# Token loop of a state-space scan: four fill banks, one pair of drive banks, and another place for the drive in TensorE's step

**Profile.** The page is one execution under the profiler, slowest core; times in us unless marked ns, Lnnn a source line. Parts: engine busy times, 40 slices in busy tenths (PEclk is TensorE's granted clock), DMA queues, the critical chain, the costliest instruction groups (busy, mean ns, idle before and its releaser), DMA issues.

```text
span 2374.3 us, 41887 instructions
## 1 busy us (share of the span) xinstructions
PE 2000.9 (84%) x15732; PEld 1256.1 (53%) x15732; DVE 1441.7 (61%) x3752; ACT 890.6 (38%) x1506; POOL 214.1 (9%) x215
## 2 busy tenths in 40 slices
PE   2699986778875777899998639999999999879996
PEld 1467763455553454567776324444444444337775
DVE  5844446666566455422334729999999999943332
ACT  1344432333432333343332544444444444223331
POOL 0310000100000000000001410100101001000000
PEclk9899996878988778899999855555555555569998
DMA  6000002222002122100001451121111121200000
GB/s 252 0 1 0 0 28 60 49 56 43 2 0 58 39 59 58 48 1 0 0 0 38 120 112 41 39 46 43 42 43 40 44 44 43 78 27 1 0 0 18
DMA packets 172382, 93.31 MB, mean 39 GB/s; under 512 B 89312, under 2 KB 166032, under 8 KB 171408
## 3 DMA queue, kind: packets, MB, share of 16 engines
q1 hardware_dynamic: 171432, 91.08, 15.6%
q10 hardware_dynamic: 816, 0.39, 0.1%
HBM read 68.09 MB, written 22.96 MB: 38 GB/s over the span
## 4 chain that ended last, share of the span: by engine, by line
PE 46%; issue 32%; DVE 14%; DMA 3%; ACT 2%; POOL 2%; SPq 1%; POOLq 0%; DVEq 0%; ACTq 0%
PE bank L811 10%; PE bank L794 9%; PE bank L1172 6%; PE bank L1142 6%; PE bank L1158 4%; DVE arena L1452 3%; DVE arena L1445 3%; ACT arena L1278 1%; DVE arena L491 1%; PE bank L467 1%; DMA arena<-arena 1%; PE bank L1092 1%; DMA arena<-k_scr 1%; POOL rstd L261 1%; PE bank L1186 1%
## 5 line engine op out<-in xcount | busy, mean ns | idle before, releaser
L811 PEld LDWEIGHTS bank<-arena 128*128 128x128 f32 x3520 | 418.8, 196 | 57.8 <-issue 40.5
L811 PE MATMUL bank<-arena 128*128 128x128 f32 x3520 | 424.6, 280 | 16.2 <-DVE y L979 14.6
L1278 ACT ACTIVATE arena<-bank 128x512 f32<-128x512 f32 x512 | 277.9, 594 | 390.3 <-PE bank L1142 390.3
L794 PE MATMUL bank<-normed_t,arena 128*128 128x512 f32 x896 | 409.9, 606 | 7.3 <-DVE arena L922 4.4
L1445 DVE TENSOR_TENSOR arena<-arena 128x512 f32<-128x512 f32 x512 | 328.8, 683 | 77.8 <-ACT arena L1278 43.3
L976 DVE SCALAR_TENSOR_TENSOR y<-bank,gates,y 128x128 f32<-128x128 f32 x480 | 135.2, 344 | 348.3 <-PE bank L811 346.4
L1142 PEld LDWEIGHTS bank<-arena 18*128 18x128 bf16 x4096 | 201.7, 115 | 250.4 <-ACT arena L1278 184.1
L1452 DVE TENSOR_TENSOR arena<-bank,arena 128x512 f32<-128x512 f32 x512 | 328.0, 682 | 0.0
L1142 PE MATMUL bank<-arena 18*128 18x64 bf16 x4096 | 275.9, 281 | 54.6 <-DMA arena<-dtp_scr 28.7
L1172 PE MATMUL bank<-arena 128*32 128x256 f32 x2048 | 276.8, 634 | 2.1 <-DVE arena L1452 2.1
L794 PEld LDWEIGHTS bank<-normed_t,arena 128*128 128x128 f32 x896 | 167.2, 194 | 188.9 <-issue 175.7
(11 more groups left out here) (266 smaller groups left out, 1969.9 us busy)
## 6 DMA issues: line engine op xcount, KB each, us to landing
arena<-q_scr SPq DMA_DIRECT2D x48, 192.0 KB
arena<-k_scr SPq DMA_DIRECT2D x48, 192.0 KB
arena<-dtp_scr SPq DMA_DIRECT2D x192, 48.0 KB
arena<-up_scr SPq DMA_DIRECT2D x128, 72.0 KB
arena<-bp_scr SPq DMA_DIRECT2D x128, 36.0 KB
arena<-in_f_up SPq DMA_DIRECT2D x2, 2048.0 KB
arena<-in_f_down SPq DMA_DIRECT2D x2, 2048.0 KB
q_scr<-arena SPq DMA_DIRECT2D x8, 384.0 KB, 2.6
```

What stands on the lines that cost most here:

```text
L794: pe.matmul(bank[:, u % 4, :], up[:, u * P:(u + 1) * P], normed_t[:, :], start=True, stop=True)\
L811: m = pe.matmul(bank[:, 4 + i % 2, t_ * D:(t_ + 1) * D], hidden(k, i, f, slice(t_ * P, (t_ + 1) * P)), down[:, (h0 + f) * D:(h0 + f + 1) * ...
L1278: act.activation(to, bank[:, f % 2, :].rearrange("p (d x u) -> p x d u", d=8, u=2), ACT.Exp).then_inc(ss["decay"], 1)
```

**Starting point.**

| what | value |
|---|---|
| median of 3 executions | 2374.98 us (2373.54 to 2387.97) |
| profiled execution | 2376.05 us, its span 2374.3 us |
| TensorE busy, whole span | 2000.9 us (84%) |
| VectorE busy, whole span | 1441.7 us (61%) |
| ScalarE busy, whole span | 890.6 us (38%) |
| granted TensorE clock | 0.770 over the span, 0.50 from 1390 to 2020 us |
| multiplications and additions of the loop | from 1422.4 to 2095 us |

**Task.**

```python
def step(h, inp):
    xt, Bt, Ct, dtt, det = inp
    h = jnp.where(det, jax.lax.stop_gradient(h), h)
    A_bar = jnp.exp(A[None] * dtt[:, :, None])
    h = A_bar * h + dtt[:, :, None] * Bt[:, None, :] * xt[:, :, None]
    yt = jnp.einsum('bdn,bn->bd', h, Ct)
    return (h, yt)
...
_, ys = jax.lax.scan(step, h0, xs)
y = jnp.moveaxis(ys, 0, 1)
y = y + D * x_conv
y = y * jax.nn.silu(z)
return y @ W_out
```

**Change tried.** Fills rotate over banks 0 to 3 instead of 0 and 1, so a fill waits for the exponential four banks back instead of two. The drive has banks 4 and 5 alone instead of two alternating pairs, so the drive of a token waits for the additions of the token before it, half by half. In TensorE's step the drive of s + 1 moves behind the read-out of s - 1 and the fills. ScalarE and VectorE read from the new banks; their own work is unchanged.

```diff
--- before.py
+++ after.py
@@ -1073,6 +1073,10 @@
             pair_of_groups, kb = divmod(two, FILLS // QD)
             return 2 * pair_of_groups + n, kb
 
+        def fill_bank(f):
+
+            return f % 4
+
         def padded_head(act, g):
             act.wait_ge(xt_ready, unit_no("a3", g) + 1)
             if g >= 2:
@@ -1136,10 +1140,10 @@
                         if dd == 0:
                             if kb == 0:
                                 pe.wait_ge(ss[f"dt_in{dg}"], 16 * PARTS * (c + 1))
-                            if f:
-                                pe.wait_ge(ss["decay"], f - 1 + n)
+                            if f >= 4:
+                                pe.wait_ge(ss["decay"], f - 3 + n)
                         rows = slice(QUAD * dg, QUAD * dg + ROWS_K)
-                        m = pe.matmul(bank[:, n, dd * 64:(dd + 1) * 64], a_stat[rows, kb * 8 + dd, :],
+                        m = pe.matmul(bank[:, fill_bank(f + n), dd * 64:(dd + 1) * 64], a_stat[rows, kb * 8 + dd, :],
                                   dt_mov[rows, :, kb * 8 + dd].rearrange("r (t a) -> r a t", a=PAIRS),
                                       start=True, stop=True)
                         if dd == 7:
@@ -1150,12 +1154,12 @@
                 sc, tq = divmod(s_, SUB)
                 if tq == 0:
                     pe.wait_ge(ss[f"u_in{sc % 2}"], 16 * 4 * (sc // 2 + 1))
-                if s_ >= 2:
-                    pe.wait_ge(ss["h"], 2 * (s_ - 1))
                 for pair in (0, 2, 1, 3):
                     pg, pp = divmod(pair, 2)
+                    if s_ and pp == 0:
+                        pe.wait_ge(ss["h"], 2 * s_ - 1 + pg)
                     rows = slice(64 * pg, 64 * pg + ROWS_K)
-                    m = pe.matmul(bank[:, 2 + pg + 2 * (s_ % 2), pp * DI:(pp + 1) * DI], b_stat[rows, sc % 2, 2 * tq + pp, :],
+                    m = pe.matmul(bank[:, 4 + pg, pp * DI:(pp + 1) * DI], b_stat[rows, sc % 2, 2 * tq + pp, :],
                                   u_mov[rows, sc % 2, 2 * tq + pp, :], start=True, stop=True)
                 m.then_inc(ss["b"], 1)
 
@@ -1205,13 +1209,13 @@
             pe.wait_ge(ss["c_raw"], GROUPS)
             for s_ in range(SEQ):
                 c, tt = divmod(s_, CH)
-                if s_ + 1 < SEQ:
-                    drive(s_ + 1)
                 if s_:
                     read_out(s_ - 1)
                 if c + 1 < NCH:
                     for k in range(fills_by(tt - 1) if tt else 0, fills_by(tt), 2):
                         fill_two((c + 1) * FILLS + k)
+                if s_ + 1 < SEQ:
+                    drive(s_ + 1)
                 if c and tt == 4:
                     turn(c - 1)
                 if c and tt == 6:
@@ -1275,7 +1279,7 @@
                 dg, kb = fill_place(f)
                 k8 = dg * (FILLS // QD) + kb
                 to = decay[c % 2].rearrange("p a t d u -> p (a t) (d u)")[:, :, 16 * k8:16 * (k8 + 1)].rearrange("p x (d u) -> p x d u", u=2)
-                act.activation(to, bank[:, f % 2, :].rearrange("p (d x u) -> p x d u", d=8, u=2), ACT.Exp).then_inc(ss["decay"], 1)
+                act.activation(to, bank[:, fill_bank(f), :].rearrange("p (d x u) -> p x d u", d=8, u=2), ACT.Exp).then_inc(ss["decay"], 1)
 
             def take_turned(c):
                 act.wait_ge(ss["gt_psum"], c + 1)
@@ -1449,7 +1453,7 @@
                     of = slice(2 * n, 2 * n + 2)
                     dve.wait_ge(ss["ah"], 2 * s_ + 1 + n)
                     now = hstate[:, s_ % 2, of, :]
-                    dve.tensor_tensor(now, bank[:, 2 + n + 2 * (s_ % 2), :].rearrange("p (a d) -> p a d", d=DI), now, ALU.add)\
+                    dve.tensor_tensor(now, bank[:, 4 + n, :].rearrange("p (a d) -> p a d", d=DI), now, ALU.add)\
                        .then_inc(ss["h"], 1)
 
             def gate(c, n):
```

**Outcome.** New time over old: 0.9895, so faster.

The kernel after takes 2352.54 us (median of 3 executions, 2351.62 to 2356.14) against 2374.98 us: 22.4 us less, a ratio of 0.9895 with a 95% interval from 0.9852 to 0.9938. Its profiled span is 2349.8 us, 24.5 us less than before.

The account below looks back on a forecast made before the run. The prediction took VectorE to set the token loop's pace, with TensorE almost as full. From 2375 us it took 13 (opening), 17 (chunk heads) and 3 (projection), giving 2342 us, between 2326 and 2369.

Parts of the forecast that it names:

- The opening: Before the loop, fills and exponents of chunk 0: four banks save about 15 us on the path, counted as 13.
- late data: In the opening, the drive's data could come late, so 13 us were counted instead of about 15.
- The head of a chunk: First token of each chunk: VectorE's 1.46 us idle falls to 0.3, 15 x 1.15, about 17 us saved.
- The wait behind the projection: VectorE's 0.99 us wait behind each chunk's projection shrinks little, 0.2 x 15, counted as 3 us saved.
- one pair of drive banks: In the token loop, the next drive waits for this token's additions; its 0.61 us fits within multiplications of 1.28 us.
- The rival: Token loop: the drive's tighter wait loses 0.18 us in each of 256 tokens, 46 us, 2388 us; slower by over 1% 0.11.
- the cyclic order of drive, read-out and fills: In TensorE's step, this order was claimed the same as before, so the read-out comes no later.

**Why the prediction was right, and where its sum was off.**

The prediction was 2342 us, between 2326 and 2369, with faster by over 1% as the likeliest; the kernel came to 2352.54 us, 22.4 us or 1.05% faster. The direction and the mechanism were right, the size was two thirds of the 33 us forecast. That the gain is past 1% at all is by little: the interval of the ratio, 0.9852 to 0.9938, holds 0.99.

The main cause of the measured gain is that four banks take away the wait of TensorE's fills for ScalarE's exponentials, at two places: at the head of each chunk, its first token, which makes two pairs of fills, and in the opening, where all 32 exponentials of chunk 0 are taken before the loop starts. With the old two-bank waits put back from chunk 1 on, the kernel took 2375.75 us, as much as before the change; VectorE's wait at the head of each chunk grew from 0.40 to 1.63 us. With them put back in the opening alone it took 2362.46 us, and the loop (from the first exponential to the last additions) grew by 5.8 us. The Trainium skill, Perfetto Trace Analysis, section Matmuls, advises that independent matmul groups rotate through PSUM banks so that one group's evacuation overlaps the next one's matmuls. This case's traces agree: the 32 exponentials of the opening ran in 16.97 us without a gap, where with two banks they came in pairs 2.12 us apart.

Point by point:

- The opening was counted as 13 us saved (15 less an allowance of 2 for late data). Taken by itself it saved 15.96 us (33.03 to 17.07 us between the first exponential and the first multiplication). But 9.80 us of this went at once into a wait of VectorE for chunk 1's dt, the step sizes that its fills multiply. This is the term that was mis-sized: late data was named as a risk, for the drive's data, and priced at 2 us; it was another load, dt, and cost 10. The prediction followed the sooner end of the opening to the loop's first instruction only, and not to the next load that the loop needs: the transfers of chunk 1's dt stood last in SyncE's queue.
- The times show how the lead was lost. Counted from the first exponential, these transfers were issued at 17.1 us before and at 16.8 us after (1406.38 - 1389.33 and 1404.12 - 1387.29). The fills that need them began at 32.6 us before and were ready to begin at 16.3 us after (1421.91 - 1389.33 and 1413.77 - 10.20 - 1387.29). The change brought the use forward by 16 us and the issue hardly at all, so that a lead of 15.5 us became none. As the new order puts the drive of token 1 behind those fills, their wait reached VectorE after one token. With two groups of these transfers moved up in the queue, to 8.2 us after the first exponential (1397.21 - 1389.05), TensorE's weight loads waited 0.52 us for them and VectorE not at all; the loop took 674.6 instead of 684.7 us, and the kernel 2347.4 us.
- The head of a chunk was expected to keep 0.3 us of its 1.46 us wait; it kept 0.40. The wait behind the projection was expected to shrink by 0.2 from 0.99 us; it shrank by 0.30, though not by the banks: it was 0.69 us too with the two-bank waits put back in the chunks. Together 1.35 us a chunk were promised, and these two waits did shrink by 1.36, but the period by 1.08 only. The difference is in short waits that come with the new order and the one drive pair, as they stood there too with the two-bank waits put back: after the change the additions at 1676.81 and 1682.78 us begin 1.39 and 1.37 us behind their multiplications, where the same ones began 1.21 and 1.22 us behind before (1733.65 - 1732.44 and 1739.76 - 1738.54). The count was off by one as well: 14 heads had the wait, not 15. So 15.1 us came of the 20 forecast.
- That one pair of drive banks costs nothing in an ordinary token was right. Timeline of VectorE in the kernel after, two ordinary tokens:

```profile
1655.03 1.28 DVE L1449 TENSOR_TENSOR arena<-arena 128x512 f32<-128x512 f32 x2
1656.23 1.28 DVE L1456 TENSOR_TENSOR arena<-bank,arena 128x512 f32<-128x512 f32 x2
1657.43 1.28 DVE L1449 TENSOR_TENSOR arena<-arena 128x512 f32<-128x512 f32 x2
1658.63 1.28 DVE L1456 TENSOR_TENSOR arena<-bank,arena 128x512 f32<-128x512 f32 x2
```

  Starts are 1.20 us apart, a token takes 2.40 us with no idle time, as in the kernel before. The rival, a loss of 0.18 us in each of 256 tokens (46 us), did not come. The tighter coupling shows only where TensorE has extra work: with the old waits for banks but the new order, a chunk took 42.64 us against 42.48 before, 0.16 us more.
- The prediction took the cyclic order of drive, read-out and fills as unchanged. That is true of the order, but the token index shifts by one: after the drive now comes the read-out of this token instead of the one before. This shift is essential. With four fill banks, one drive pair and the drive in its old place, a token took 4.23 us and the kernel 2777.94 us.

**What to carry to other kernels.**

Where two engines fill and drain a buffer in turn, places for one pair of fills made each pair cost about the sum of both (2.12 us here), and places for two pairs only the longer of the two, the exponentials (1.06 us); look for it in the prologue, where no other work hides it, and where a step makes two pairs at once. When a prologue is made shorter, follow every load that the following steps use back to its place in the issuing queue: a load that was issued 15 us ahead of its use behind a slow opening was late behind a fast one. When a double buffer is given up, first move its producer in the in-order engine's program so that nothing that the consumer needs sooner stands behind it.

**What the runs showed of the hardware.**

The dt transfers of 48 KB each took long from issue to use, and much of it passed while SyncE was still issuing them. In the kernel after, the first fill of chunk 1 needs three of them; they were issued from 1404.12 us on, behind the eight loads of the stream (128 KB each), and the second and third held SyncE for 3.12 and 2.68 us:

```profile
1404.65 3.12 SPq L1526 DMA_DIRECT2D arena<-dtp_scr  x1
...
1407.81 2.68 SPq L1526 DMA_DIRECT2D arena<-dtp_scr  x1
```

So 6.4 of the 9.65 us from the first issue to the fill at 1413.77 were issue (to 1410.49), and 3.3 us came behind it. In the four traces with this place in the queue (before, after, and with two-bank waits in the opening or in the chunks) the first three took 6.2 to 7.1 us to issue. Moved ahead of the stream's loads, they took 2.1 us (1397.21 to 1399.34), and all six of the first two groups 3.93 us; the DMA engines were then busy for 40% of the time (1397 to 1406 us) instead of 76% (1402 to 1417 us). When they landed there is not known closely: TensorE was busy with other work almost until its fills began at 1405.36 us. So the sooner place in the queue gave both a sooner issue and a faster one. The Trainium skill, DMA: Bandwidth & Descriptors, section Queues, rings and completion order, states that each DMA engine takes up the descriptors of a ring in order; that fits transfers that come late behind others of their queue. No run here shows which of the loads ahead held the issue up, or what the transfers take by themselves.
